# Three sequences of cross-attention prepared in consecutive steps inside the end of self-attention, and the second pipeline started one step earlier

## The chip, the cores and the metric

The kernel runs on one core of a Trainium2 chip. The metric is the time of one execution on the device in microseconds (us). The engines are PE (matrix products), ACT (activations and copies), DVE (vector work), POOL (elementwise work and gathers), and SP, which here issues DMAs. Each works through its own list of instructions in order; semaphores tie the lists together, so a waiting instruction holds up everything behind it on its engine.

## The reference

One decoder layer over 16 sequences of 128 tokens, model width 256: causal self-attention with 16 query heads and one shared key/value head, cross-attention with 32 heads of 8 over a context of width 128 with a rotary turn of queries and keys, and a mixture of 16 experts (4 per token) with a shared expert.

```python
x = x + attn(layernorm(x), q_w, k_w, v_w, o_w, ...)                 # self, causal
q = rope(layernorm(x) @ Wq, pos);  k, v = split(ctx @ Wkv);  k = rope(k, pos)
x = x + softmax(q @ k.T / sqrt(8)) @ v @ Wout + bout                # cross
x = x + routed_experts(layernorm(x)) + sigmoid(h @ sh_gate_w) * shared(h)
```

## The kernel before

`attention` runs two hand-written pipelines over the 16 sequences, self and cross, and then `mixture` runs the experts behind a barrier of all engines. The order of every engine's work is fixed by the code: `attention` counts a step t from -7 upward, and in each step every engine first issues self-attention's share for t and then cross-attention's share for its own step c = t - BEHIND. Before the change BEHIND is 19. Self-attention ends at t = 17. Cross-attention runs from c = -8 to c = 34; it treats half a sequence's heads (16 of 32) in each step, so a sequence b takes two steps, c = 2b and c = 2b + 1.

Self-attention's PE work in a step, in order: `shifted(t)` (L480, scores of sequence t with the row maximum already subtracted), `turn_max(t+1)` (L488), `values(t-1)` (L498), `scores(t+2)` (L519 and L524, unshifted scores from which DVE takes the maxima, L380), the transposes of the output of t-2 (L543), of the row sums (L558), the output projection of t-2 (L564) and the projections of t+4 (L575 to L580). From t = 12 on the last of these is empty, from t = 14 on `scores` too.

Cross-attention prepares a sequence b in these stages, before the change at these steps:

- SP loads its context, `b_ctx` (L654), at c = 2b - 8, and DVE takes the statistics (L696, L699) in the same step.
- DVE normalises it into `b_xn` (L711) at c = 2b - 7, and PE transposes `b_xn` and `b_ctx` (L884, L885) at the end of that step. ACT copies the result into `b_xcT` (L769).
- PE projects queries and keys (L862, L863) into the PSUM bank `mid` at c = 2b - 6.
- DVE multiplies them by the rotary tables (`b_by_cos`, `b_by_sin`, L705) at c = 2b - 5, POOL adds these up into `b_rot` (L680, L681), and SP moves `b_rot` in 8 DMAs (L665) into the operand stack `b_qk`.
- PE computes the scores (`scores`, L833) of half h at c = h - 3, DVE takes their maxima (L718, L719), PE turns them (L796), ACT copies them (`b_mT`, L745), SP moves them into `b_qk` (L658), and PE computes the shifted scores (L788) of half h at c = h. ACT exponentiates these (L736).

The transposes (L884) write the PSUM bank that the shifted scores overwrite, so `shifted` waits for the copy `xcT_done`. In self-attention the function `crossed(t)` says how many of these copies `shifted(t)` has to wait for.

Of the kernel before, what the change touches and what calls it, by code (L numbers as in the profile page):

```python
# [34 lines left out]

BEHIND = 19

# [242 lines left out]
def self_attention(nc, g, tmp):  # L280
# [49 lines left out]
    def crossed(t):  # L330

        return (t - 1 - BEHIND + 7) // 2 + 1

# [132 lines left out]
    def tensor(pe, c):  # L466
# [70 lines left out]
        b = c - 2  # L537
# [48 lines left out]
def cross_attention(nc, io, g, before, tmp):  # L586
# [40 lines left out]

    FIRST, LAST = -8, NH + 2
    STACK = 16 * 8
# [20 lines left out]
    def sync(sp, c):  # L650
        b = batch(c + 8)
        if b is not None:
# [3 lines left out]
        if b is not None:  # L656
            sp.wait_ge(mT_out, b + 1)
            sp.dma_start(qk[HD_B:P:32, b % SL, :, 0, :], mT[:, b % 2, :]).then_inc(mrow_in[b % 2], 16)  # L658
        b = batch(c + 5)
        if b is not None:  # L660
# [6 lines left out]
    def gpsimd(pool, c):  # L667
        b = batch(c + 8)
        if b is not None:
# [17 lines left out]
    def vector(dve, c):  # L687
        b = batch(c - 4)
        if b is not None:
            dve.wait_ge(out_done, b + 1)  # L690
            dve.wait_ge(ob_added, b + 1)
            nc.vector.tensor_tensor(x[:, b, :], mid[:, 0:D], x[:, b, :], ALU.add).then_inc(x_added, 1)
        b = batch(c + 8)
        if b is not None:
# [4 lines left out]
            nc.vector.bn_aggr(mv[:, b % 2, :], stats[:, b % 2, :]).then_inc(ln_aggr, 1)  # L699
        b = batch(c + 5)  # L700
# [6 lines left out]
        b = batch(c + 7)  # L707
        if b is not None:
# [22 lines left out]
    def scalar(act, c):  # L731
# [34 lines left out]
        b = batch(c + 7)  # L766
        if b is not None:
            act.wait_ge(trx_done, b + 1)
            nc.scalar.copy(xcT[:, b % 4].rearrange("p k t -> p (k t)"), s2[:, 1, 0, 0:3 * P]).then_inc(xcT_done, 1)  # L769

    def tensor(pe, c):
# [43 lines left out]
        def scores(h, c):  # L815
# [31 lines left out]
        if b is not None:  # L847
# [3 lines left out]
            last.then_inc(tb_done, 1)  # L851
        b = batch(c + 6)
        if b is not None:
            pe.wait_ge(xcT_done, b + 1)
            need(pe, x_added, (c - 4) // 2 + 1)
            if b == 0:
                pe.wait_ge(before["qkv_out"], NB)
                pe.wait_ge(g["ready"]["permuted"], 7)
                pe.wait_ge(g["ready"]["wb_in"], 48)
            for part in range(2):  # L860
                for k in range(KC):
                    nc.tensor.matmul(mid[:, 2 * P * part:2 * P * part + P], g["wqB"][:, k, part, :], xcT[:, b % 4, k, :], start=(k == 0), stop=(k == KC - 1))  # L862
                last = nc.tensor.matmul(mid[:, 2 * P * part + P:2 * P * part + 2 * P], g["wkB"][:, part, :], xcT[:, b % 4, KC, :], start=True, stop=True)  # L863
            last.then_inc(proj_done, 1)
        b = batch(c - 3)
        if b is not None:
# [5 lines left out]
            last.then_inc(trO_done, 1)  # L872
        b = batch(c + 7)
        if b is not None:
            pe.wait_ge(xn_done, b + 1)
            pe.wait_ge(ctx_in[b % 2], 16 * (b // 2 + 1))
            if half(c):
                pe.wait_ge(exp_done, 2 * c + 2)
            if c < 0:
                pe.wait_ge(before["exp_done"], 2 * min(c + BEHIND + 1, NB))  # L880
                pe.wait_ge(before["xnT_done"], NB)
            need(pe, v_out, min((c + 1) // 2, NB - 1) + 1)
            for k in range(KC):
                nc.tensor.transpose(s2[:, 1, 0, P * k:P * k + P], xn[:, b % 2, P * k:P * k + P], g["ident"][:])  # L884
            nc.tensor.transpose(s2[:, 1, 0, 2 * P:3 * P], ctx[:, b % 2, :], g["ident"][:]).then_inc(trx_done, 1)  # L885
        b = batch(c - 3)
# [764 lines left out]
```

## Time and profile before

| | us |
|---|---|
| three runs | 737.21, 741.32, 750.63 (median 741.32) |
| the profiled execution | 732.41 |
| its span, first to last instruction | 730.6 |
| attention, up to the start of `mixture`'s first products | about 391 of the span |
| PE busy over the span | 668.4 (91%) |

In the trace, the last full steps of self-attention start with L480 at 123.13 (t = 11), 130.77, 139.85, 148.61 and 157.90 (t = 15); the first shifted scores of cross-attention (c = 0) start at 185.50 and those of c = 2 at 200.15. Times below are us from the start of the span. A row of instructions is: start, length, engine, line, operation, output<-inputs, count, and in brackets the idle time of the engine before it with what ended it. "PEclk" is the clock granted to PE as a share of full speed: 1.00 is 2.4 GHz, 0.50 is 1.2 GHz.

### The profile page before, as it was taken

Reading aid. Unit: us, or ns where it says so; the run is one execution under the profiler, and the core shown is the slowest. Engines: PE = TensorE matmul, PEld = TensorE weight load, DVE = VectorE, ACT = ScalarE, POOL = GpSimd, SP = SyncE. Lnnn points to the kernel's source line nnn. Section 1 sums busy time; section 2 is a strip of 40 time slices with the busy share of each in tenths; the row PEclk is TensorE's granted clock in tenths of the full one; section 3 lists DMA queues with packets and bytes.
Section 4 is the critical chain, followed back from the end, with each engine's and each line's share of the span. In section 5 each row is a group of like instructions: output and inputs, shape, how many; then the busy total and the mean of one; then the engine's idle time right before and its main releaser. Section 6 shows DMA issues by size and latency. Waiting matters only on the chain. (4 is left out here: it accounts for less than half of the span.)

```text
span 730.6 us, 18365 instructions
## 1 busy us (share of the span) xinstructions
PE 668.4 (91%) x6839; PEld 511.6 (70%) x6839; DVE 379.7 (52%) x814; ACT 287.1 (39%) x646; POOL 326.4 (45%) x421
## 2 busy tenths in 40 slices
PE   4799999876899999999875899899999999999997
PEld 4677777545787878787752588667777777777885
DVE  3566654436466666665417899643222222222678
ACT  1455555431244444444533622133433333333321
POOL 2357644343112121211004532567777777776332
PEclk9999999989699999999976999999999999999999
DMA  7000000001121111111006891133333333332871
GB/s 211 14 14 10 10 10 14 14 16 26 21 35 29 34 29 33 30 33 25 11 2 205 220 253 33 32 93 102 106 104 101 102 107 103 102 102 88 286 254 43
DMA packets 49556, 55.85 MB, mean 76 GB/s; under 512 B 8462, under 2 KB 43776, under 8 KB 49472
## 3 DMA queue, kind: packets, MB, share of 16 engines
q1 hardware_dynamic: 39124, 33.16, 17.0%
q0 software_dynamic: 7584, 20.72, 8.9%
q8 instruction: 59, 0.97, 0.6%
q10 hardware_dynamic: 2764, 0.80, 0.5%
q14 instruction: 25, 0.20, 0.1%
HBM read 34.34 MB, written 14.55 MB: 67 GB/s over the span
## 5 line engine op out<-in xcount | busy, mean ns | idle before, releaser
L1555 PE MATMUL s<-wx,routed_out 128*128 x316 | 109.4, 469 | 0.3 <-issue 0.3
L1405 DVE TENSOR_TENSOR routed_out<-s,routed_out 128x176 f32<-128x176 f32 x79 | 27.0, 342 | 142.3 <-ACT routed_out L1252 142.1
L736 ACT ACTIVATE b_pt<-s 128x1024 f32<-128x1024 f32 x64 | 63.5, 1020 | 76.4 <-PE s L788 76.4
L1193 POOL DMA_INDIRECT slot_rows<-stage,dest x79 | 78.1, 989 | 28.9 <-issue 19.8
L1166 POOL DMA_INDIRECT routed_in<-normed_rows,token x79 | 77.2, 977 | 24.0 <-issue 20.6
L1574 PE MATMUL last<-wx,routed_out 88*128 x316 | 81.5, 380 | 0.6 <-DVE routed_out L1410 0.6
L718 DVE TENSOR_REDUCE b_mx<-s 128x8 f32<-128x1024 f32 x32 | 39.2, 1224 | 70.8 <-PE s L833 70.8
L1555 PEld LDWEIGHTS s<-wx,routed_out 128*128 128x128 f32 x316 | 54.8, 193 | 18.2 <-issue 1.7
L1174 POOL TENSOR_TENSOR h_full<-h_full,silu_gate 128x512 f32<-128x512 f32 (+1 forms) x24 | 34.8, 1450 | 69.4 <-ACT h_full L1233 69.4
L1574 PEld LDWEIGHTS last<-wx,routed_out 88*128 88x128 f32 x316 | 53.6, 190 | 5.6 <-issue 1.4
L1258 ACT COPY stage<-last 128x256 f32<-128x256 f32 x79 | 29.4, 372 | 61.5 <-PE last L1574 61.5
L680 POOL TENSOR_TENSOR b_rot<-b_by_cos,b_by_sin 128x256 f32<-128x256 f32 x16 | 12.4, 775 | 91.7 <-DVE b_by_cos L705 84.2
L1252 ACT ACTIVATE routed_out<-s 128x176 f32<-128x176 f32 x79 | 25.1, 318 | 63.6 <-PE s L1555 63.6
L380 DVE TENSOR_REDUCE a_mx<-s 128x8 f32<-128x1024 f32 x16 | 19.6, 1223 | 56.6 <-PE s L524 56.6
L833 PE MATMUL s<-b_qk 8*128 8x128 f32 x1024 | 39.4, 292 | 8.1 <-ACT b_pt L736 4.3
L1499 PE MATMUL s<-sd,h_full 128*128 128x256 f32 (+1 forms) x192 | 45.7, 382 | 0.7 <-POOL h_full L1174 0.7
L833 PEld LDWEIGHTS s<-b_qk 8*128 8x128 f32 x1024 | 33.9, 194 | 15.9 <-issue 12.3
L1428 DVE SCALAR_TENSOR_TENSOR x_sb<-wx,share,x_sb 128x256 f32<-128x256 f32 x64 | 37.7, 607 | 11.9 <-DMA wx<-slot_rows 10.2
L1499 PEld LDWEIGHTS s<-sd,h_full 128*128 128x128 f32 (+1 forms) x192 | 35.5, 189 | 6.9 <-POOL h_full L1174 1.8
L788 PE MATMUL s<-b_qk 9*128 9x128 f32 x1024 | 38.8, 289 | 1.6 <-DVE b_mx L718 1.0
L788 PEld LDWEIGHTS s<-b_qk 9*128 9x128 f32 x1024 | 32.7, 192 | 8.8 <-issue 5.9
L719 DVE TENSOR_REDUCE b_mx<-s 128x8 f32<-128x1024 f32 x32 | 38.9, 1214 | 0.0
(271 smaller groups left out, 1387.7 us busy)
## 6 DMA issues: line engine op xcount, KB each, us to landing
wx<-slot_rows SPq DMA_DIRECT2D x16, 512.0 KB, 8.8
b_qk<-b_rot SPq DMA_DIRECT2D x128, 32.0 KB
wx<-in_w_gate SPq DMA_DIRECT2D x4, 528.0 KB
wx<-in_w_up SPq DMA_DIRECT2D x4, 528.0 KB
wx<-in_w_down SPq DMA_DIRECT2D x4, 528.0 KB
x_sb<-in_x SPq DMA_DIRECT2D x4, 512.0 KB, 6.4
normed_rows<-stage SPq DMA_DIRECT2D x4, 512.0 KB, 3.6
out<-x_sb SPq DMA_DIRECT2D x16, 128.0 KB, 3.5
```

Of the source, the lines that this page charges most:

```text
L718: nc.vector.tensor_reduce(rows[:, 0:2], s2[:, 0].rearrange("p a (n k) -> p a n k", n=4), AX.X, ALU.max).then_inc(max_done, 1)
L719: nc.vector.tensor_reduce(rows[:, 2:4], s1[:].rearrange("p a (n k) -> p a n k", n=4), AX.X, ALU.max).then_inc(max_done, 1)
L736: nc.scalar.activation(pt[:, c % 2, u].rearrange("p h q -> p (h q)"), s2[:, u].rearrange("p a n -> p (a n)"), ACT.Exp, scale=HD_B ** -0.5) ...
L788: last = nc.tensor.matmul(second_bank(i)[:, P * n:P * n + P], pair[:, 1, :], pair[:, 0, :], start=(n == 0), stop=(n == 3))
L833: last = nc.tensor.matmul(first_bank(i)[:, P * n:P * n + P], pair[:, 0, :], pair[:, 1, :], start=(n == 0), stop=(n == 3))
L1166: nc.gpsimd.indirect_dma_start(out=xg[:, n % RING, :], out_offset=None, in_=normed_rows[:, :], in_offset=bass.IndirectOffsetOnAxis(ap=toke ...
L1174: nc.gpsimd.tensor_tensor(h[0:r, u % 2, :], h[0:r, u % 2, :], sg[0:r, u % 2, :], ALU.mult).then_inc(h_done, 1)
L1193: nc.gpsimd.indirect_dma_start(out=slot_rows[:, :], out_offset=bass.IndirectOffsetOnAxis(ap=dest[:, n:n + 1].bitcast(U32), axis=0), in_=ys ...
L1428: last = nc.vector.scalar_tensor_tensor(x[:, b, :], yb[:, b, D * j:D * j + D], share[:, j, b:b + 1], x[:, b, :], ALU.mult, ALU.add)
L1499: last = nc.tensor.matmul(ps, h[0:r, u % 2, cols], sd[0:r, q, :], start=(q == 0 and i % 2 == 0), stop=(q == NCH - 1 and i % 2 == 1))
L1555: last = nc.tensor.matmul(s2[:, n % 2, 0, 0:2 * FE], xT[:, n % 2, P * k:P * k + P], wx[:, bass.ds(e, 1), 2 * FE * k:2 * FE * k + 2 * FE].r ...
L1574: last = nc.tensor.matmul(last2[:, n % 2, 0:D], hT[0:FD, n % 2, P * k:P * k + P], wx[0:FD, bass.ds(e, 1), col:col + D].rearrange("p a n -> ...
```

## The change

The first AHEAD = 3 sequences of cross-attention go through the preparation one a step, and BEHIND becomes 18, so that the whole of cross-attention stands one step earlier. `projected(b)` gives the step in which sequence b is projected: -6, -5, -4 for the first three and then 0, 2, 4, ... `front(c)` is the inverse. In steps t:

| | before | after |
|---|---|---|
| context of b = 0, 1, 2, 3 loaded | 11, 13, 15, 17 | 10, 11, 12, 16 |
| transposed (L884, after the change L798) | 12, 14, 16, 18 | 11, 12, 13, 17 |
| projected (L862, after L881) | 13, 15, 17, 19 | 12, 13, 14, 18 |
| rotary products on DVE, sums on POOL, 8 DMAs | 14, 16, 18, 20 | 13, 14, 15, 19 |
| first scores (L833, after L865), c = -3 | 16 | 15 |
| first shifted scores (L788, after L820), c = 0 | 19 | 18 |

The transposes of the first three sequences now stand in the middle of self-attention's PE step, where its own transposes of `a_xn` stood; that of b = 3 is the first thing of c = -1. The projection of b = 3 at c = 0 stands ahead of the scores. Each projection newly waits for `sin_done` of the sequence before, because both use `mid`. From b = 4 on, statistics (with the small POOL work on them) and normalisation stand one step c earlier than they did, on steps of the other parity; the steps c from 2 on hold the same PE work as before.

```diff
-BEHIND = 19
+BEHIND = 18
+AHEAD = 3
+def projected(b):
+    return b - 2 * AHEAD if b < AHEAD else 2 * (b - AHEAD)
+def front(c):
+    return next((b for b in range(NB) if projected(b) == c), None)
...
     def crossed(t):
-        return (t - 1 - BEHIND + 7) // 2 + 1
+        return sum(projected(b) - 1 <= t - 1 - BEHIND for b in range(NB))
...
+        elif c - BEHIND < -1:
+            g["cross"]["turn_x"](pe, c - BEHIND)
...
-    FIRST, LAST = -8, NH + 2
+    FIRST, LAST = -2 * AHEAD - 3, NH + 2
...
     def sync(sp, c):
-        b = batch(c + 8)
+        b = front(c + 2)
         if b is not None:
             need(sp, trx_done, b - 1)
             sp.dma_start(ctx[:, b % 2, :], io["ctx"][b]).then_inc(ctx_in[b % 2], 16)
...
-        b = batch(c + 5)
+        b = front(c - 1)
...
     def vector(dve, c):
...
-        b = batch(c + 8)
+        b = front(c + 3)
             dve.wait_ge(before["x_added"], b + 1)
...
-        b = batch(c + 5)
+        b = front(c - 1)
             dve.wait_ge(proj_done, b + 1)
...
-        b = batch(c + 7)
+        b = front(c + 2)
             dve.wait_ge(rstd_done, b + 1)
...
+    def turn_x(pe, c):
+        b = front(c + 1)
+        if b is None:
+            return
+        pe.wait_ge(xn_done, b + 1)
+        pe.wait_ge(ctx_in[b % 2], 16 * (b // 2 + 1))
...
+        def project(b, c):
...
             pe.wait_ge(xcT_done, b + 1)
+            need(pe, sin_done, b)
...
+        if c == -1:
+            turn_x(pe, c)
         shifted(c)
         turn_max(turned(c))
         values(c - 1)
+        if c == 0:
+            project(front(c), c)
         scores(c + 3, c)
...
+        if c != 0:
+            project(front(c), c)
...
+        if c >= 0:
+            turn_x(pe, c)
```

Three places of the order. On PE, from the transposes of the row sums of step t = 14 to the first shifted scores of t = 15, before:

```order
L558 MATMUL last<-ident,a_sums 128x128 [waits a_sums_out]
L558 MATMUL last<-ident,a_sums 128x128 x3
L564 MATMUL s<-woT,a_oT 128x256 [waits a_oT_done]
L564 MATMUL s<-woT,a_oT 128x256
L884 MATMUL s<-ident,b_xn 128x128 [waits a_exp_done,a_xnT_done,ctx_in1,b_s_xn_done]
L884 MATMUL s<-ident,b_xn 128x128
L885 MATMUL s<-ident,b_ctx 128x128
L480 MATMUL s<-a_q,a_k 128x512 [waits a_oT_done,a_xnT_done,a_x_added,a_exp_done,b_s_xcT_done,a_max_done,mrow_in1]
```

and after:

```order
L571 MATMUL last<-ident,a_sums 128x128 [waits a_sums_out]
L571 MATMUL last<-ident,a_sums 128x128 x3
L577 MATMUL s<-woT,a_oT 128x256 [waits a_oT_done]
L577 MATMUL s<-woT,a_oT 128x256
L881 MATMUL last<-b_xcT,wqB 128x128 [waits b_s_sin_done,b_s_xcT_done]
L881 MATMUL last<-b_xcT,wqB 128x128
L882 MATMUL last<-b_xcT,wkB 128x128
L881 MATMUL last<-b_xcT,wqB 128x128 x2
L882 MATMUL last<-b_xcT,wkB 128x128
L491 MATMUL s<-a_q,a_k 128x512 [waits a_oT_done,a_xnT_done,a_x_added,a_exp_done,b_s_xcT_done,a_max_done,mrow_in1]
```

The transposes of b = 1 (L884) have gone from here to the middle of t = 12, and the projection of b = 2 stands here, with its wait for `b_s_sin_done`, the rotary products of b = 1.

On SP, up to the first move of turned maxima `b_mT` (L658, after L671), before (L654 loads `b_ctx`, L665 moves `b_rot`), from the context of b = 2 on:

```order
L654 DMA b_ctx<-in_ctx 128x128 [waits b_s_trx_done]
L665 DMA b_qk<-b_rot 4x8x256 [waits b_s_rot_done]
L665 DMA b_qk<-b_rot 4x8x256 x3
L665 DMA b_qk<-b_rot 4x8x256 [waits b_s_rot_done]
L665 DMA b_qk<-b_rot 4x8x256 x3
L654 DMA b_ctx<-in_ctx 128x128 [waits b_s_trx_done]
L658 DMA b_qk<-b_mT 4x8x128 [waits b_s_mT_out]
```

and after (L667, L678), from the first move of b = 1's `b_rot` on:

```order
L678 DMA b_qk<-b_rot 4x8x256 [waits b_s_rot_done]
L678 DMA b_qk<-b_rot 4x8x256 x3
L678 DMA b_qk<-b_rot 4x8x256 [waits b_s_rot_done]
L678 DMA b_qk<-b_rot 4x8x256 x3
L678 DMA b_qk<-b_rot 4x8x256 [waits b_s_rot_done]
L678 DMA b_qk<-b_rot 4x8x256 x3
L678 DMA b_qk<-b_rot 4x8x256 [waits b_s_rot_done]
L678 DMA b_qk<-b_rot 4x8x256 x3
L667 DMA b_ctx<-in_ctx 128x128 [waits b_s_trx_done]
L671 DMA b_qk<-b_mT 4x8x128 [waits b_s_mT_out]
```

The last `b_ctx` row in each is the context of b = 3. Before, it stood behind the 8 moves of b = 1; now it stands behind these and the 8 of b = 2, and ahead of `b_mT`.

On PE, the steps c = -1 and the start of c = 0, before:

```order
L796 MATMUL s<-nident,b_mx 128x128 [waits b_s_max_done]
L833 MATMUL s<-b_qk 128x128 [waits b_s_mT_out,b_s_max_done,qk_in1]
L833 MATMUL s<-b_qk 128x128 x15
L884 MATMUL s<-ident,b_xn 128x128 [waits a_xnT_done,a_exp_done,b_s_v_out,ctx_in1,b_s_xn_done]
L884 MATMUL s<-ident,b_xn 128x128
L885 MATMUL s<-ident,b_ctx 128x128
L788 MATMUL s<-b_qk 128x128 [waits b_s_v_out,b_s_max_done,b_s_xcT_done,b_mrow_in0,a_x_added]
L788 MATMUL s<-b_qk 128x128 x15
L833 MATMUL s<-b_qk 128x128 [waits b_s_exp_done,b_s_mT_out,b_s_max_done]
```

and after:

```order
L798 MATMUL s<-ident,b_xn 128x128 [waits a_xnT_done,a_exp_done,b_s_v_out,ctx_in1,b_s_xn_done]
L798 MATMUL s<-ident,b_xn 128x128
L799 MATMUL s<-ident,b_ctx 128x128
L828 MATMUL s<-nident,b_mx 128x128 [waits b_s_max_done]
L865 MATMUL s<-b_qk 128x128 [waits b_s_mT_out,b_s_max_done,qk_in1]
L865 MATMUL s<-b_qk 128x128 x15
L820 MATMUL s<-b_qk 128x128 [waits b_s_v_out,b_s_max_done,b_s_xcT_done,b_mrow_in0,a_x_added]
L820 MATMUL s<-b_qk 128x128 x15
L881 MATMUL last<-b_xcT,wqB 128x128 [waits b_s_sin_done,b_s_xcT_done]
L881 MATMUL last<-b_xcT,wqB 128x128
L882 MATMUL last<-b_xcT,wkB 128x128
```

The transposes of b = 3, with their wait for `ctx_in1`, have gone from behind the scores to the head of the step, ahead of the turning of the maxima, and the projection of b = 3 has gone ahead of the scores of c = 0.

## Rows read from the trace of the kernel before

**Rows 1.** Stretches: bounds, length, busy us of each engine (count), PEclk, DMA.

```profile
123.13:130.77 7.64, 7.61 (x102) 5.43 (x101) 3.41 (x6) 3.86 (x9) 2.43 (x4) 1.00 0.04 10
130.77:139.85 9.08, 6.54 (x89) 3.82 (x88) 3.97 (x8) 4.34 (x10) 3.89 (x7) 1.00 0.07 17
139.85:148.61 8.76, 8.74 (x96) 5.34 (x96) 3.06 (x5) 3.03 (x5) 2.43 (x4) 0.81 0.04 10
148.61:157.90 9.29, 5.11 (x40) 2.66 (x40) 3.27 (x9) 3.39 (x6) 4.61 (x9) 0.99 0.00 1
157.90:166.29 8.39, 8.11 (x46) 4.78 (x46) 1.19 (x4) 2.84 (x4) 3.12 (x6) 0.61 0.22 39
166.29:185.50 19.21, 12.45 (x151) 9.28 (x151) 11.37 (x20) 2.78 (x8) 5.74 (x10) 0.90 0.16 28
185.50:194.55 9.05, 7.83 (x79) 6.93 (x79) 3.80 (x5) 2.37 (x4) 0.74 (x2) 0.50 0.10 21
194.55:200.15 5.60, 4.57 (x103) 3.76 (x102) 2.94 (x5) 2.56 (x4) 2.15 (x3) 0.94 0.05 13
200.15:212.23 12.08, 11.68 (x226) 9.81 (x226) 7.87 (x12) 5.74 (x10) 2.90 (x5) 1.00 0.18 33
```

**Rows 2.** Timeline of PE, steps t = 12 to 14.

```profile
135.02 0.60 PE L558 MATMUL last<-ident,a_sums 128*128 128x128 f32 x4
...
138.64 0.44 PE L884 MATMUL s<-ident,b_xn 128*128 128x128 f32 x2 [1.86 <-DVE b_xn L711]
...
147.18 0.61 PE L862 MATMUL last<-b_xcT,wqB 128*128 128x128 f32 x4
...
152.91 1.13 PE L564 MATMUL s<-woT,a_oT 128*128 128x256 f32 x4
156.70 0.44 PE L884 MATMUL s<-ident,b_xn 128*128 128x128 f32 x2 [2.66 <-DVE b_xn L711]
```

**Rows 3.** Timeline of PE, t = 16 to the first shifted scores of cross-attention.

```profile
172.25 0.44 PE L884 MATMUL s<-ident,b_xn 128*128 128x128 f32 x2 [1.55 <-DVE b_xn L711]
...
178.35 0.49 PE L796 MATMUL s<-nident,b_mx 128*128 128x128 f32 x2 [0.51 <-DVE b_mx L719]
181.91 2.09 PE L833 MATMUL s<-b_qk 8*128 8x128 f32 x32 [3.07 <-DMA b_qk<-b_rot]
...
185.50 2.09 PE L788 MATMUL s<-b_qk 9*128 9x128 f32 x32 [0.67 <-ACT b_xcT L769]
```

**Rows 4.** Timeline of SP's DMA queue.

```profile
134.29 1.53 SPq L654 DMA_DIRECT2D b_ctx<-in_ctx  x1
...
157.25 5.32 SPq L665 DMA_DIRECT2D b_qk<-b_rot  x8
162.62 0.45 SPq L654 DMA_DIRECT2D b_ctx<-in_ctx  x1
```

**Rows 5.** DMA issues from 133, 142 and 161 on; last column us to landing.

```profile
b_ctx<-in_ctx SPq DMA_DIRECT2D x1, 64.0 KB, 3.0
b_ctx<-in_ctx SPq DMA_DIRECT2D x1, 64.0 KB, 1.9
b_ctx<-in_ctx SPq DMA_DIRECT2D x1, 64.0 KB, 4.0
```

**Rows 6.** Timeline of DVE.

```profile
138.18 0.40 DVE L711 TENSOR_SCALAR b_xn<-x_sb,b_mv,b_rstd 128x256 f32<-128x256 f32 x1
...
155.04 0.68 DVE L705 TENSOR_TENSOR b_by_cos<-last,rope 128x512 f32<-128x512 f32 x1
155.64 0.68 DVE L705 TENSOR_TENSOR b_by_sin<-last,rope 128x512 f32<-128x512 f32 x1
...
166.03 0.42 DVE L696 BATCH_NORM_STATS2 b_stats<-x_sb 128x6 f32<-128x256 f32 x1
...
175.94 1.22 DVE L718 TENSOR_REDUCE b_mx<-s 128x8 f32<-128x1024 f32 x1 [0.16 <-PE s L833]
```

**Rows 7.** Timeline of ACT, the copy of the first turned maxima.

```profile
178.88 0.26 ACT L745 COPY b_mT<-s 32x128 f32<-32x128 f32 x1 [1.90 <-PE s L796]
```

More of the change, by code:

```diff
@@ L692, in vector @@
             nc.vector.tensor_tensor(x[:, b, :], mid[:, 0:D], x[:, b, :], ALU.add).then_inc(x_added, 1)
-        b = batch(c + 8)
+        b = front(c + 3)
         if b is not None:
@@ L699, in vector @@
             nc.vector.bn_aggr(mv[:, b % 2, :], stats[:, b % 2, :]).then_inc(ln_aggr, 1)
-        b = batch(c + 5)
+        b = front(c - 1)
         if b is not None:
@@ L706, in vector @@
                                         g["rope"][:, table, b, :].unsqueeze(1).broadcast_to([P, 4, P]), ALU.mult).then_inc(done, 1)
-        b = batch(c + 7)
+        b = front(c + 2)
         if b is not None:
@@ L765, in scalar @@
             nc.scalar.copy(oT[:, b % 2].rearrange("p k t -> p (k t)"), s2[:, 1, 1, 0:D]).then_inc(oT_done, 1)
-        b = batch(c + 7)
+        b = front(c + 1)
         if b is not None:
@@ L769, in scalar @@
             nc.scalar.copy(xcT[:, b % 4].rearrange("p k t -> p (k t)"), s2[:, 1, 0, 0:3 * P]).then_inc(xcT_done, 1)
+    def turn_x(pe, c):
+        b = front(c + 1)
+        if b is None:
+            return
+        pe.wait_ge(xn_done, b + 1)
+        pe.wait_ge(ctx_in[b % 2], 16 * (b // 2 + 1))
+        if half(c):
+            pe.wait_ge(exp_done, 2 * c + 2)
+        if c < 0:
+            pe.wait_ge(before["exp_done"], 2 * min(c + BEHIND + 1, NB))
+            pe.wait_ge(before["xnT_done"], NB)
+        need(pe, v_out, min((c + 1) // 2, NB - 1) + 1)
+        for k in range(KC):
+            nc.tensor.transpose(s2[:, 1, 0, P * k:P * k + P], xn[:, b % 2, P * k:P * k + P], g["ident"][:])
+        nc.tensor.transpose(s2[:, 1, 0, 2 * P:3 * P], ctx[:, b % 2, :], g["ident"][:]).then_inc(trx_done, 1)
+    g["cross"]["turn_x"] = turn_x
     def tensor(pe, c):
@@ L834, in scores @@
             last.then_inc(s1_done, 1)
+        def project(b, c):
+            if b is None:
+                return
+            pe.wait_ge(xcT_done, b + 1)
+            need(pe, sin_done, b)
+            need(pe, x_added, (c - 4) // 2 + 1)
+            if b == 0:
+                pe.wait_ge(before["qkv_out"], NB)
+                pe.wait_ge(g["ready"]["permuted"], 7)
+                pe.wait_ge(g["ready"]["wb_in"], 48)
+            for part in range(2):
+                for k in range(KC):
+                    nc.tensor.matmul(mid[:, 2 * P * part:2 * P * part + P], g["wqB"][:, k, part, :], xcT[:, b % 4, k, :], start=(k == 0), stop=(k == KC - 1))
+                last = nc.tensor.matmul(mid[:, 2 * P * part + P:2 * P * part + 2 * P], g["wkB"][:, part, :], xcT[:, b % 4, KC, :], start=True, stop=True)
+            last.then_inc(proj_done, 1)
+        if c == -1:
+            turn_x(pe, c)
         shifted(c)
@@ L851, in tensor @@
             last.then_inc(tb_done, 1)
[L852 to L864, printed above, removed]
+        if c != 0:
+            project(front(c), c)
         b = batch(c - 3)
@@ L872, in tensor @@
             last.then_inc(trO_done, 1)
[L873 to L885, printed above, removed]
+        if c >= 0:
+            turn_x(pe, c)
         b = batch(c - 3)
```

## The prediction

> **What bounds the kernel now.** I read the stretches [rows 1] first: length against busy time, then the clock. PE is busy 7.61 of 7.64 us in t = 11, the last full step of self-attention, so there a PE instruction is worth its length. Between 130.77 and 200.15 it is not: busy shares fall to 6.54 of 9.08, 5.11 of 9.29 and 12.45 of 19.21, and the granted clock falls to 0.81, 0.61, 0.90 and 0.50. The change works on this stretch alone, 77.02 us from the start of t = 11 (123.13) to the start of c = 2 (200.15). After it the two pipelines' PE order is the old one, and `mixture` starts behind a barrier, so what is won or lost here goes to the end of the kernel unchanged. The PE timeline [rows 2, 3] says what the idle time waits for: the normalised rows `b_xn` of b = 0, 1, 2 (1.86, 2.66 and 1.55 us), the moves of `b_rot` of b = 1 (3.07) and the copy `b_xcT` of b = 3 (0.67).
>
> **What the change removes.** The transposes of b = 0 to 2 now stand a step behind the normalisation, in mid-step: 1.86 + 2.66 + 1.55 us of waits go, and with them the wait of `shifted` for the copy that followed. The wait of 3.07 for `b_rot` goes too, since that data is moved two steps before its scores. What matters is what is late next, so I walk the new order from 123.13, at full clock first, with the old lengths.
>
> t = 11. 7.64 [rows 1] plus the transposes of b = 0, 0.4 (0.44 by [rows 2]), plus a new wait. In the old t = 12 SP issued the context at 134.29 [rows 4], 3.52 after the step's start at 130.77, behind the moves of `a_q`; the place where the transposes will stand comes at 135.02, at 4.25 [rows 2]. The new t = 11 has the same pattern. That first load took 3.0 to land [rows 5], the slowest of the two issued into a short queue, and its own issue took 1.53 where others take 0.45 [rows 4]; the other took 1.9. For the first load I take 3.0, so it waits 3.52 + 3.0 - 4.25 = 2.3. Sum 10.3.
>
> t = 12. From 130.77 PE was through with its step at 138.64 - 1.86 = 136.78, so 6.0; transposes of b = 1, 0.4; its context with 1.9 to land waits 3.52 + 1.9 - 4.25 = 1.2; the projection of b = 0, 148.61 - 147.18 = 1.43 [rows 1, 2]. Sum 9.0.
>
> t = 13. The projection of b = 1 now waits for `sin_done` of b = 0, and DVE makes those products after the maxima, the residual and the normalisation of the output. DVE was through with these at 138.18, 7.4 after the start [rows 6]; the two products take 155.64 + 0.68 - 155.04 = 1.3. So the projection starts at 8.7, where PE is ready at 6.4: a new wait of 2.3 with `shifted(14)` queued behind it and the exponentials behind that. Sum 8.7 + 1.4 = 10.1.
>
> t = 14. The same wait for b = 1. The products ended at 156.32 in the old step, 7.7 after 148.61 [rows 6]; PE's output projection was through at 152.91 + 1.13 = 154.04 [rows 2]. Wait 2.3, sum 9.1.
>
> t = 15 to the end of its output projection: 154.04 - 148.61 = 5.4, no projection behind it.
>
> From there to c = 0 a chain decides that does not run over PE. DVE: the residual to the end of the products, 156.32 - 154.04 = 2.3, plus statistics of b = 3, 0.5 [rows 6], so 2.8. POOL and SP: first move of `b_rot` of b = 2 at 157.25, 0.9 later; 8 moves take 5.3; then the context of b = 3, which behind 8 moves takes 4.0 to land [rows 4, 5]. That is 13.0. The transposes of b = 3 head the step c = -1 and wait for it, and behind them stand the turned maxima and the scores. Transposes 0.4, turning and copy 178.88 + 0.26 - 178.35 = 0.8 [rows 3, 7], scores 1.1 (half of the 2.09 at the low clock, [rows 3]), the first maxima 1.2 and hand-over [rows 6]: 16.8. Up to the transposes PE has less to do than 13.0: of its 12.45 busy in 166.29 to 185.50 [rows 1], 2.1 are the last scores, 1.4 a projection and 1.1 these transposes; 7.8 stay, with short waits about 9. So PE stands idle there for about 4.
>
> c = 0 and 1. Shifted scores 1.1, projection 1.4 (it lies in the time of the exponential that the scores wait for), scores 1.1, first maxima 1.3; then c = 1 at 5.60 [rows 1], 5.2 at full clock. Sum 10.1.
>
> Together 10.3 + 9.0 + 10.1 + 9.1 + 5.4 + 16.8 + 10.1 = 70.8 against 77.0: 6.2 less at full clock.
>
> **The clock.** The old 77.0 contain low-clock time: 8.76 for t = 13 where the same work makes 6.0 + 1.4 = 7.4 (1.3), and 8.39 for t = 15 where it makes 5.4 + 1.4 = 6.8 (1.6); c = 0 ran at 0.50 throughout [rows 1]. Each drop followed idle PE time, of 1.86, 2.66 and 3.07 us [rows 2, 3]. The new order has idle times of 2.3, 1.2, 2.3, 2.3 and 4 at the same spacing, so I charge the same two drops, 2.9, and one at c = -1. With scores, shifted scores and half a projection at half speed the last costs 1.0 + 1.0 + 0.7 = 2.7; if it lasts through c = 0 as it did, 1.7 more. Likeliest sum: -6.2 + 2.9 + 2.7 = -0.6 us. Bounds: -6.2 with no drop, -6.2 + 2.9 + 4.4 = +1.1 with the old one.
>
> Here the Trainium skill bears, in "TensorE: Matmul & The Clock Gate", section "HAM oscillation — how this bites in real kernels": waits for a DMA between short bursts of matmuls re-throttle PE, so that each burst starts cold. The trace agrees that each drop followed a wait (1.86, 2.66, 3.07 us). It speaks against the change, which puts two DMA waits where there were none, and gives the slower rival below. "DMA: Bandwidth & Descriptors", "Anatomy of one DMA", puts the fixed cost of a transfer at about 2.0 us; by that page, as an estimate, the first context would wait 1.3 instead of 2.3 and the sum would be -1.6. The row says 3.0, and I go by it.
>
> **What costs nothing.** The scores of half 0 stand in t = 15, where PE has 4 us to spare. Statistics and normalisation of later sequences change steps by 0.5 us on a DVE that is busy 7.87 of 12.08 [rows 1]. The move of `a_mT` in t = 14 stands behind the 8 moves of `b_rot` of b = 0 now; these end at 8.7 + 0.9 + 5.3 - 10.1 = 4.8 after the step's start, and its data is wanted at 9.1.
>
> **Rivals.** A: PE keeps its clock, because the gaps are spread over mid-step. Then the sum is -6.2, 735.1. For it: two of the gaps are 1.2 and below 2.3; against it: 1.86 was enough. B, slower: the gaps of t = 11 to 14, one in each step, keep the clock low through all of them. At 1.3 to 1.6 a step (t = 12 to 15) that is 5.8, and 4.4 for c = -1 to 1: -6.2 + 10.2 = +4.0, 745.3. It decides once low clock costs over 6.2. C: the contexts in t = 11 and 12 take the 4.0 of a full queue. That adds 1.0 + 2.1, so +2.5, 743.8; against it, only `a_q` moves stand ahead of them. That the order is not moved as told is excluded by the rows of the order.
>
> **How the numbers follow.** The profiled execution took 732.41, below all three runs (737.21 to 750.63, median 741.32); I put the sum on the median: 741.32 - 0.6 = 740.7. Chances: 0.55 for it, A 0.2, B 0.2, C 0.05. The runs spread 2%, so about 2% (15 us) is what can be told from no change, and no case reaches it. The range runs from A to B, 735 to 745, and 3 on either side for the shift of a median of such runs: 732 to 748. Faster by over 2%: 0.03; slower: 0.02.
>
> **What the new profile would show.** PE waits for DMA `b_ctx` at the transposes (L798) in t = 11 and 12, and about 4 us at c = -1; it waits for DVE's `b_by_sin` at L881 in t = 13 and 14, about 2.3 each; the wait of 3.07 for `b_rot` is gone; granted clock below 1 in t = 13 or 14 and at c = -1 and 0. The steps' lengths should be 10.3, 9.0, 10 to 11.5 and 9 to 10.5. The forecast is wrong if contexts land before PE is there, if the third clock drop doesn't come, or if the steady steps of 12.08 us for two, which I take as unchanged, are not.

## The result and the profile after

The changed kernel took 748.02 us (median of 4 runs, 744.58 to 749.6) against 739.62 for the kernel before; the ratio is 1.0133 (95% interval 1.0083 to 1.0184). Its profiled execution took 749.6, span 747.8. Forecast were 740.7 and a gain of 0.6: the kernel is slower, and the time lies at the upper end of the range of 732 to 748, just outside it. The forecast had put at about 2% what a few runs can tell from no change; with all later runs of both kernels the means are 5.5 us apart, with a standard error of 0.9, so the sign is shown and the size is smaller than in this first comparison. Ratios here and below leave out, for both kernels, the executions more than 1.5% above the fastest of their kernel; medians, means and lengths hold all of them.

The stretches of the changed kernel that answer to [rows 1]: steps t = 11 to 14, t = 15 to the start of c = 0, c = 0 and 1, c = 2 and 3.

```profile
128.47:139.07 10.60, 7.93 (x105) 5.74 (x104) 4.86 (x11) 5.18 (x14) 4.64 (x9) 1.00 0.05 13
139.07:147.83 8.76, 8.76 (x100) 5.73 (x100) 3.09 (x5) 3.46 (x6) 3.22 (x6) 0.81 0.09 25
147.83:159.03 11.20, 8.41 (x100) 5.96 (x99) 4.98 (x9) 3.34 (x6) 4.52 (x7) 0.92 0.02 4
159.03:169.88 10.85, 8.23 (x49) 4.40 (x49) 2.21 (x5) 2.94 (x5) 3.83 (x6) 0.77 0.14 23
169.88:193.62 23.74, 14.75 (x170) 9.90 (x170) 10.95 (x20) 4.98 (x11) 6.01 (x11) 0.88 0.17 30
193.62:210.66 17.04, 15.65 (x179) 12.77 (x180) 6.66 (x10) 4.93 (x8) 2.84 (x5) 0.50 0.05 10
210.66:227.76 17.10, 16.86 (x226) 14.30 (x226) 7.99 (x12) 5.78 (x10) 2.84 (x5) 0.67 0.10 19
```

The PE timeline of the changed kernel, the rows that answer to [rows 2, 3]:

```profile
134.05 0.41 PE L798 MATMUL s<-ident,b_xn 128*128 128x128 f32 x2 [1.16 <-issue]
139.07 1.14 PE L491 MATMUL s<-a_q,a_k 17*128 17x512 f32 x8 [1.51 <-ACT b_xcT L782]
...
156.67 0.73 PE L881 MATMUL last<-b_xcT,wqB 128*128 128x128 f32 x4 [2.79 <-DVE b_by_sin L718]
...
168.37 0.68 PE L881 MATMUL last<-b_xcT,wqB 128*128 128x128 f32 x4 [2.43 <-DVE b_by_sin L718]
...
188.30 0.66 PE L798 MATMUL s<-ident,b_xn 128*128 128x128 f32 x2 [4.26 <-issue]
...
193.62 2.09 PE L820 MATMUL s<-b_qk 9*128 9x128 f32 x32 [1.49 <-issue]
```

And SP's queue with the landing of the context of b = 3 (the last row, from the view of DMA issues), which answers to [rows 4, 5]:

```profile
131.99 0.58 SPq L667 DMA_DIRECT2D b_ctx<-in_ctx  x1
...
169.13 15.00 SPq L678 DMA_DIRECT2D b_qk<-b_rot  x16
184.17 0.44 SPq L667 DMA_DIRECT2D b_ctx<-in_ctx  x1
```

```profile
b_ctx<-in_ctx SPq DMA_DIRECT2D x1, 64.0 KB, 4.0
```

The waits for `b_xn` and `b_rot` are gone. In their place stand waits for the context (1.16), for ACT's copy (1.51), for the rotary products (2.79, 2.43) and for the context of b = 3 (4.26: issued at 184.17 behind 16 moves, landed 4.0 later, just ahead of the transposes at 188.30). The rows of the two waits for a context say "issue", that is, they name no releaser; the landing times do. From the start of t = 11 to c = 0 that is 65.15 us against 62.37. Then comes what the forecast had not: the four steps c = 0 to 3 take 34.14 instead of 26.73, with PE busy for 32.51 of them, at a granted clock of 0.50 and 0.67. At t = 11 the changed kernel already stands 5.3 us behind (128.47 against 123.13), though PE's order up to there is the same in both.

### The profile page after: what moved, and what is told of

It reads as the page before. It is cut to its first block and busy times, and to the rows that moved or that the text cites. A ratio compares the mean times of both kernels' runs of the same rounds, so it can differ in the third digit from the quotient of the medians.

```text
span 747.8 us, 18369 instructions
## 1 busy us (share of the span) xinstructions
PE 684.4 (92%) x6839; PEld 524.5 (70%) x6839; DVE 376.8 (50%) x814; ACT 286.9 (38%) x646; POOL 326.1 (44%) x421
## 5 line engine op out<-in xcount | busy, mean ns | idle before, releaser
L731 DVE TENSOR_REDUCE b_mx<-s 128x8 f32<-128x1024 f32 x32 | 39.2, 1224 | 81.7 <-PE s L865 81.6
L684 POOL TENSOR_TENSOR b_rstd<-b_mv,ln_eps 128x1 f32<-128x1 f32 x16 | 3.2, 198 | 126.2 <-DVE b_mv L712 126.2
L865 PE MATMUL s<-b_qk 8*128 8x128 f32 x1024 | 41.2, 301 | 4.7 <-ACT b_pt L749 2.9
L865 PEld LDWEIGHTS s<-b_qk 8*128 8x128 f32 x1024 | 35.5, 203 | 12.8 <-issue 11.8
L820 PE MATMUL s<-b_qk 9*128 9x128 f32 x1024 | 41.2, 302 | 2.9 <-issue 1.5
L1459 DVE SCALAR_TENSOR_TENSOR x_sb<-wx,share,x_sb 128x256 f32<-128x256 f32 x64 | 37.8, 609 | 11.8 <-DMA wx<-slot_rows 10.1
L820 PEld LDWEIGHTS s<-b_qk 9*128 9x128 f32 x1024 | 34.8, 203 | 10.7 <-issue 9.1
L436 ACT ACTIVATE a_pt<-s 128x1024 f32<-128x1024 f32 x32 | 32.4, 1017 | 21.8 <-PE s L491 21.8
```

What stands on the lines that cost most here:

```text
L436: nc.scalar.activation(pt[:, c % 2, u].rearrange("p h q -> p (h q)"), s2[:, u].rearrange("p a n -> p (a n)"), ACT.Exp, scale=HD_A ** -0.5) ...
L731: nc.vector.tensor_reduce(rows[:, 0:2], s2[:, 0].rearrange("p a (n k) -> p a n k", n=4), AX.X, ALU.max).then_inc(max_done, 1)
L820: last = nc.tensor.matmul(second_bank(i)[:, P * n:P * n + P], pair[:, 1, :], pair[:, 0, :], start=(n == 0), stop=(n == 3))
L865: last = nc.tensor.matmul(first_bank(i)[:, P * n:P * n + P], pair[:, 0, :], pair[:, 1, :], start=(n == 0), stop=(n == 3))
L1459: last = nc.vector.scalar_tensor_tensor(x[:, b, :], yb[:, b, D * j:D * j + D], share[:, j, b:b + 1], x[:, b, :], ALU.mult, ALU.add)
```

## Experiments

Two measures are used beside the ratio. A span and its mean granted clock give the time at the low clock of that run: 2 x (1 - clock) x span, since the low level is half of the full one (747.8 and 0.934 give 98.7 us). Over all 196 executions whose clock is on record the span grows by 0.33 us per us of low-clock time, and each kernel lies on a line of its own, with a spread of about 1 us. Where that line meets no low-clock time is called the length at full clock. It lies beyond every run (the least low-clock time is 47 us), so only its differences between kernels are used, as differences at equal low-clock time. And each trace gives the stretch from t = 11 to c = 0 ("transition") and the one from c = 0 to c = 4; two or three numbers are two or three traces. All later runs stand in one table:

| kernel | runs | median, us | ratio to before (95%) | length at full clock | mean low-clock time | transition | c = 0 to 4 |
|---|---|---|---|---|---|---|---|
| before, all runs | 91 | 741.6 | | 711.5 | 85 | 62.4, 62.4 | 26.7, 33.7 |
| change, all runs | 20 | 745.9 | | 715.2 | 90 | 65.2, 64.6, 65.3 | 34.1, 31.8, 31.6 |
| e1, change again | 4 | 744.93 | 1.0138 (1.003 to 1.0245) | 714.0 | 93 | 64.6 | 31.8 |
| e2, context early | 10 | 743.18 | 1.0084 (1.0036 to 1.0133) | 712.1 | 89 | 60.7 | 31.9 |
| e3, 16 transposes | 4 | 743.95 | 1.0127 (1.001 to 1.0243) | 715.0 | 86 | 64.5 | 31.7 |
| e4, context and products early | 10 | 736.29 | 0.9992 (0.9954 to 1.0031) | 707.4 | 81 | 53.9 | 33.4 |
| e5, before again | 10 | 744.10 | 1.0071 (1.0009 to 1.0133) | 711.3 | 97 | 62.4 | 33.7 |
| e6, 40 transposes | 10 | 745.63 | 1.0081 (1.0027 to 1.0136) | 716.4 | 83 | 67.9 | 31.9 |
| e7, BEHIND = 19 | 5 | 757.68 | 1.0293 (1.0214 to 1.0373) | 716.6 | 116 | 67.8 | 32.0 |
| e8, all early | 4 | 726.59 | 0.9865 (0.979 to 0.9941) | 700.7 | 72 | 46.1 | 33.4 |
| e9, change again | 12 | 745.05 | 1.0087 (1.0046 to 1.0128) | 715.6 | 89 | 65.3 | 31.6 |
| e10, products early | 10 | 742.25 | 1.0004 (0.9961 to 1.0047) | 710.5 | 92 | 58.2 | 34.1 |
| e11, all early, projection behind | 4 | 719.30 | 0.9754 (0.9675 to 0.9832) | 700.4 | 57 | 46.1 | 26.8 |
| e12, before, normalised early | 10 | 739.46 | 0.9991 (0.9945 to 1.0038) | 707.5 | 92 | 55.3 | 34.2 |
| e13, change, projection behind | 10 | 744.88 | 1.0083 (1.0028 to 1.0138) | 715.3 | 87 | 65.8 | 33.9 |
| e14, e8 again | 4 | 728.17 | 0.9822 (0.9715 to 0.993) | 701.1 | 77 | 46.1 | 33.6 |
| e15, e11 again | 4 | 724.67 | 0.9708 (0.9585 to 0.9832) | 700.1 | 65 | 46.1 | 33.7 |

**e1, e5, e9: the two kernels again.** No edit. Theory L, in the expectations below, says that a long stretch at the low clock behind c = -1 belongs to the change and is its loss; theory W, that the waits it brought cost their length and no more.

> The changed kernel once more, unchanged, as the partner of the next three. Theory L (a long stretch at the low clock, set off by the idle PE at c = -1, is the loss): 1.010 to 1.018 of the kernel before again, and the trace again shows a granted clock near 0.5 from c = -1 for 15 us or more, while the low-clock stretch at 41 to 55 us of the first profile, in code that the change doesn't touch, is chance and need not come. Theory R (the loss is the chance of the clock in either kernel): ratio within 0.995 to 1.005 when both are run again, and no such stretch.

> The kernel before, unchanged, for a second trace of it. So far span against mean clock puts all runs on lines of one slope, about 0.31 us of span per us of low-clock time; the kernel before has 57 to 117 us of low-clock time in a run, its first trace 63. Theory L+W (the change adds about 4 us of waits, and about as much through more low-clock time): this trace has more low-clock time than the first, and part of it around c = 0 to 4 too, so that the 34 us of the changed kernel there are only partly its own. Theory L (the stretch is the change's own): around c = 0 there is again one stretch of 13.7 us or less and none after it. Ratio 0.996 to 1.004 in either case.

> The changed kernel a third time, for more pairs of span and mean clock. The kernel before, run as a study of its own, came out at 1.007 of itself, so a ratio of 1.013 alone doesn't size the change. By the lines fitted so far (slope 0.32 us of span per us at the low clock) the changed kernel is 3 to 4 us longer at equal low-clock time (715 against 711.5 at none) and its mean low-clock time is 93 us against 83 to 97. Theory W (waits only; the rest is chance): again 3 to 4.5 us longer at equal low-clock time, mean low-clock time within 80 to 97. Theory L+W: low-clock time above 92 again, ratio 1.010 to 1.016.

e5 settles most. The kernel before, in its second trace, transition and c = 0 to 4:

```profile
131.21:193.60 62.39, 51.56 (x519) 34.23 (x519) 26.36 (x49) 20.30 (x42) 22.16 (x38) 0.84 0.08 17
193.60:227.33 33.73, 31.67 (x405) 26.80 (x405) 14.79 (x21) 10.71 (x18) 5.84 (x11) 0.60 0.13 24
```

The transition is what it was (62.37), but c = 0 to 4 ran at 0.60 of the clock and took 33.73, as in the changed kernel. The second trace starts t = 11 at 131.21, 8 us later than the first. It is of a long execution (749.5), but e12 below, which is the kernel before with its statistics and normalisation one step earlier, has the same long stretch in an execution of 742.0. So neither the long stretch at the low clock nor the 5.3 us ahead of t = 11 are the change's own, and theory L is refuted as it stands. Of 17 traces only the first of the kernel before, the one I predicted from, and e11's pass c = 0 to 4 in under 31 us.

That does not say that the short stretch is rare in the kernel before, which has one trace of each kind. Over its 91 executions the low-clock time runs from 57 to 117 us, with 34 of them under 77; of the 20 executions of the changed kernel none is under 77. Twenty drawn at random from all 111 would leave out those 34 less than once in a thousand. So the change may well make executions with little low-clock time rarer. The first trace is one of the 34; in which steps the others save low-clock time no trace shows. Nor does the schedule alone decide it: e12, with the old one, has none under 77 in 10, and e6 and e13, with the new one, have 3 in 10 each.

Run as a study of its own the kernel before is 1.0071 of itself, so a ratio of under 1% proves little here, and the length at full clock has to say more. By it the change costs 3.7 us (715.2 against 711.5); by the transitions of three traces against two, 2.2 to 3.0. e1 and e9 repeat the change: e1 gave 1.0138, inside the range of theory L; e9 gave theory W's length (715.6) and low-clock time (89 us), with a ratio of 1.0087, below what more low-clock time should have made of it.

**e2, e10, e4: one wait after the other taken away.** e2 loads the context of b = 3 in t = 13; e10 runs the rotary products of b = 0 to 2 first in their steps; e4 does both.

```diff
 e2, sync
-        b = front(c + 2)
+        b = 3 if c == -5 else None if c == -2 else front(c + 2)
 e10, self-attention's vector(dve, c)
+        if c - BEHIND <= 0:
+            g["cross"]["turn_rope"](dve, c - BEHIND)   # by_cos, by_sin of front(c - BEHIND - 1)
 e10, cross-attention's vector(dve, c), in place of the products
+        if c > 0:
+            turn_rope(dve, c)
...
```

> The changed kernel with one move: the context of b = 3 is loaded in t = 13, ahead of all moves of b_rot, instead of in t = 16 behind them. The idle time of 4.26 us ahead of the transposes of b = 3 should go, and c = 0 should come about 4 us sooner after the end of the output projection of t = 15, since then the turned maxima decide. Theory L: the clock falls for a short time or not at all, and the kernel gains more than the wait, 8 to 12 us against the unchanged one (ratio to before 0.995 to 1.003). Theory W (the wait itself and no more is the loss): 4 us, ratio to before 1.006 to 1.010, with the long low-clock stretch still there.

> The changed kernel with one move: DVE's rotary products of b = 0 to 2 at the head of t = 13 to 15. The waits for sin_done (2.79 and 2.43) should go; moves of b_rot start sooner, and with the chain behind them the load of b = 3's context, which still stands behind 8 moves on SP. By lengths the two waits, 5.2, and 1 to 3 of the wait at c = -1: 711.5 to 708 at no low-clock time, against 715 for the change and 707.7 with the early context as well. If the moved products only shift the wait to a_mT behind b_rot's moves or to c = -1 (rival), 713 or more.

> The changed kernel with the early context of b = 3 and, besides, DVE's rotary products of b = 0 to 2 at the head of t = 13 to 15, ahead of self-attention's maxima, instead of behind them. The waits of 2.79 and 2.43 us of the projections for sin_done should go (PE's t = 13 near 8 us, t = 14 near 7.5 to 8), and the chain that ends in the moves of b_rot of b = 2 starts earlier. By lengths alone that is 4 us + 2.8 + 2.4 = 9 against the unchanged kernel; with theory L 12 to 18, ratio to before 0.985 to 0.997. Theory W: 9 us, ratio about 1.000.

Lengths at full clock: 3.1 less with the context, 4.7 less with the products, 7.8 less with both; the parts add up. In e2 the stretch from t = 15 to c = 0 takes 18.69 instead of 23.74; in e10 the steps t = 13 and 14 take 7.32 and 8.06 instead of 11.20 and 10.85:

```profile
150.25:157.57 7.32, 7.32 (x101) 5.29 (x100) 4.80 (x9) 3.34 (x6) 4.49 (x7) 1.00 0.03 8
157.57:165.63 8.06, 5.89 (x49) 3.81 (x49) 3.67 (x8) 2.91 (x5) 3.81 (x6) 1.00 0.22 38
```

e2 and e4 came out above what theory L wanted for them (1.0084 where it said 0.995 to 1.003, 0.9992 where it said 0.985 to 0.997), since c = 0 to 4 kept its low clock in both. Theory W gave 4 us for e2 and 9 for e4; 3.1 and 7.8 were measured. e10's length of 710.5 lies in the 708 to 711.5 that it was given.

**e3, e6: PE kept busy in the gaps.** Transposes of the identity that no result uses, 16 or 24 ahead of the wait for the context at c = -1, and in e6 also 7, 3, 3, 3 ahead of the shifted scores of c = 0 to 3.

```diff
 turn_x, its wait for ctx_in moved behind this
+        if c == -1:
+            for n in range(16):
+                nc.tensor.transpose(s2[:, 1, 0, 0:P], g["ident"][:], g["ident"][:])
```

> The changed kernel with 16 extra transposes of the identity on PE at c = -1, about 3.5 us at full clock, ahead of the wait for the context of b = 3; they write a part of PSUM that the real transposes overwrite. No wait is taken away and nothing is moved. Theory L: PE is busy in the gap, the clock stays up or falls for one short stretch, and the kernel is 5 to 10 us faster than the unchanged one. Theory W: no gain, or up to 1 us lost where the extra work is longer than the gap. If the clock stays low in spite of the filler, the drop comes from something other than this gap.

> The changed kernel with extra transposes of the identity on PE (no result uses them): 24 ahead of the wait for the context of b = 3 at c = -1, about 5.3 us at full clock, which fills the gap of 4.3 with 1 us to spare, and 7, 3, 3 and 3 ahead of the waits of the shifted scores of c = 0 to 3 (1.5, 0.8, 0.7 us idle). The gaps of t = 11 to 14 stay. If idle PE time at c = -1 to 3 sets off the low clock there, the stretches of 6.8 and 17.1 us at c = -1 to 4 that even the 16 extra transposes left should go, and the kernel is 4 to 7 us faster than the unchanged one in spite of 1 to 2 us of extra work: ratio to before 1.003 to 1.009. If the low clock comes from what PE runs in c = 0 to 3 (scores of 8 and 9 rows, no values and row sums yet), it stays, and the ratio is 1.012 to 1.018.

The PE timeline of e6, from the filling at c = -1 to the scores of c = 1:

```profile
185.31 2.78 PE L798 MATMUL s<-ident 128*128 128x128 f32 x24
189.82 0.44 PE L801 MATMUL s<-ident,b_xn 128*128 128x128 f32 x2 [1.72 <-DMA b_ctx<-in_ctx]
...
193.63 1.17 PE L825 MATMUL s<-b_qk 9*128 9x128 f32 x32 [0.51 <-DVE b_mx L731]
...
196.27 1.17 PE L870 MATMUL s<-b_qk 8*128 8x128 f32 x32
...
198.64 0.52 PE L818 MATMUL s<-ident 128*128 128x128 f32 x3 [0.57 <-issue]
199.09 1.53 PE L825 MATMUL s<-b_qk 9*128 9x128 f32 x32
...
203.14 2.09 PE L870 MATMUL s<-b_qk 8*128 8x128 f32 x32
```

Neither is faster at equal low-clock time (715.0 and 716.4 against 715.2), and c = 0 to 4 took 31.7 and 31.9 at clocks of 0.65 and 0.68. e6's ratio of 1.0081 lies in the range given for the case that idle PE sets off the low clock, but its trace and its length speak against that: it had 83 us of low-clock time on average where the change had 90. In e6 (rows above) the clock was full from t = 15 to the start of c = 0, 22.3 us, and through c = 0 (32 matmuls of scores in 1.17 us), and fell at 199.7 (the same in 2.09), where PE had been busy for 5.50 of the 6.07 us since c = 0 began and no wait in them was longer than 0.57. So the idle PE at c = -1 is not what sets off the low clock in c = 0 to 4. e6's gap was not wholly filled (1.72 us stayed). What does set it off stays open: no run changed what PE executes in these steps other than by the place of a projection and, in e6, the filling.

**e7: the step given back.** The changed kernel with BEHIND = 19.

```diff
-BEHIND = 18
+BEHIND = 19
```

> The changed kernel with BEHIND back at 19: the first three sequences one a step, but all of cross-attention one step later than in the change. The transition has a step more, in which PE has little to do, and the context of b = 3 still stands behind the 8 moves of b = 2 on SP. If the chain of DVE, POOL, SP and the context decides (my account), the step more costs what a step of the transition lasts, less the slack: 3 to 6 us against the change, ratio to before 1.016 to 1.022. If instead it is the step taken away that hurts, by piling waits on the last steps, the ratio falls to 1.000 to 1.008.

It is the slowest. The wait for the context of b = 3 stays (4.89), and the transition grows from about 65 to 67.8. By length at full clock the step is worth 1.4 us only, where I had 3 to 6; but the ratio of 1.0293 is above the 1.016 to 1.022 that I gave, as low-clock time is 116 us on average over 5 runs, against 90 in the change. The direction was right, the mechanism only a small part of it.

**e8, e14: every wait of the change taken away.** Besides e4's edits, the contexts of b = 0 and 1 load a step sooner, ACT's copy stands ahead of its copies of projections, and POOL's sums of `b_rot` stand at the head of their steps.

```diff
-        b = 3 if c == -5 else None if c == -2 else front(c + 2)
+        b = {-9: 0, -8: 1, -7: None, -5: 3, -2: None}.get(c, front(c + 2))
 self-attention's scalar(act, c), ahead of the copies of projections
+        if c - BEHIND < -1:
+            g["cross"]["copy_x"](act, c - BEHIND)
 self-attention's gpsimd(pool, c), first
+        if c - BEHIND <= 0:
+            g["cross"]["add_rot"](pool, c - BEHIND)
...
```

> The changed kernel with every wait that it brought taken apart: contexts of b = 0 and 1 loaded a step sooner and that of b = 3 in t = 13; ACT's copy b_xcT of b = 0 to 2 ahead of self-attention's copies of projections; the rotary products (DVE) and the sums b_rot (POOL) of b = 0 to 2 at the head of their steps, so that SP's moves of b_rot end before the moves of a_mT and b_mT. Against the variant with early context and early products (waits of 1.2 and 1.5 in t = 11, 1.4 in t = 15 and 2.4 ahead of the first shifted scores) 4 to 6 us should go by lengths: ratio to before 0.985 to 0.994 at equal low-clock time. If the length of the transition doesn't matter and only low-clock time does, the ratio stays at 0.997 to 1.003.

> The variant with everything early and the projection ahead of the scores at c = 0, unchanged, once more: 4 runs gave 65 to 77 us of low-clock time, mean 72. Theory P: 65 to 80 again, length at none 700 to 702. Theory C: it spreads over the same 50 to 80 as the variant with the projection behind.

```profile
122.22:168.35 46.13, 41.15 (x519) 28.83 (x519) 26.08 (x49) 19.84 (x42) 22.16 (x38) 1.00 0.13 28
168.35:201.79 33.44, 31.86 (x404) 26.52 (x405) 14.63 (x21) 10.71 (x18) 5.69 (x10) 0.60 0.08 15
```

The transition takes 46.13 against 62.37 and 65.15, at full clock throughout, though PE executes what it did (519 matmuls). Its low-clock time, 16 us in the changed kernel's transition, has gone with the waits. The length at full clock is 10.4 to 10.8 us below the kernel before. c = 0 to 4 is as long as ever, though the clock was full up to its start. Both runs of it are faster than the kernel before, 0.9865 and 0.9822, with the 1.0 outside their intervals (0.979 to 0.9941 and 0.9715 to 0.993).

**e11, e15, e13: the projection of b = 3 at c = 0 behind the scores**, as the kernel before had it; in the early variant (e11, e15) and in the change itself (e13).

```diff
-        if c == 0:
-            project(front(c), c)
         scores(c + 3, c)
...
-        if c != 0:
-            project(front(c), c)
+        project(front(c), c)
```

> The variant with everything early, but with the projection of b = 3 at c = 0 behind the scores, as the kernel before had it. If that place matters by lengths, scores of c = 0 wait about 1.2 us for the exponential and nothing covers it: 0.5 to 1.2 us longer at equal low-clock time (701.5 to 702.3). If the denser PE at c = 0 is what shortens the low-clock stretch, that stretch (27.3 us with the projection ahead) grows to over 30; if not, it stays at 17 to 27.

> The variant with everything early and the projection behind the scores at c = 0, unchanged, once more: 4 runs gave 50 to 71 us of low-clock time, mean 57. Theory P: mean below 62, median 718 to 722, ratio to before 0.970 to 0.978. Theory C: mean low-clock time 62 to 75, median 721 to 725.

> The changed kernel with one edit: the projection of b = 3 at c = 0 stands behind the scores again, as in the kernel before. Theory P (the projection ahead of the scores at c = 0 lengthens the low-clock stretch of c = 0 to 4): mean low-clock time falls from 91 to about 75 us, and by the slope of 0.32 the kernel is 4 to 5 us faster than the change, less 0.5 to 1 for the exponential that nothing covers: median near 741. Theory C (the 16 us between the two early variants were chance): low-clock time 85 to 95, length at none 715.5 to 717, median 744 to 747.

```profile
124.99:171.12 46.13, 41.15 (x519) 28.83 (x519) 26.10 (x49) 19.82 (x42) 22.14 (x38) 1.00 0.13 28
171.12:197.94 26.82, 24.15 (x405) 20.57 (x405) 14.60 (x21) 10.66 (x18) 5.67 (x10) 0.82 0.09 18
```

and e15, the same kernel once more:

```profile
169.59:203.32 33.73, 31.67 (x404) 26.80 (x405) 14.75 (x21) 10.70 (x18) 5.67 (x10) 0.60 0.08 15
```

By lengths the place is worth nothing (700.4 and 700.1 against 700.7 and 701.1; 715.3 against 715.2), so the uncovered exponential (1.23 in e11) costs no more than the cover. e11 met the short stretch again, with about 10 us at the low clock, where its two theories had over 30 or 17 to 27; e15 did not (33.7), at 0.60, behind a transition of the same length (46.12) and full clock. So one order of instructions with the same waits ahead of it makes either stretch. e13 (744.88, 87 us) and e15 (724.67, 65 us) came out, in median and low-clock time, as theory C (chance) had it. Mean low-clock time in the early variant is 57 and 65 with the projection behind, 72 and 77 with it ahead (4 runs each); in the change it is 87 against 90. Whether the place does something to the clock stays open. The kernel of e11 and e15 is the fastest of the study, 719.3 and 724.7.

**e12: another way to the same end.** The kernel before, statistics and normalisation one step earlier, nothing else moved.

```diff
-    FIRST, LAST = -8, NH + 2
+    FIRST, LAST = -9, NH + 2
 vector(dve, c); the statistics' follow-up on POOL likewise
-        b = batch(c + 8)     # bn_stats, bn_aggr
+        b = batch(c + 9)
-        b = batch(c + 7)     # b_xn
+        b = batch(c + 8)
 tensor(pe, c), projection
+            need(pe, sin_done, b)
```

> The kernel before (BEHIND = 19, two steps a sequence) with one move: statistics and normalisation of cross-attention one step earlier, and the wait of each projection for the products before it, which the old order implied. The waits of PE for b_xn (1.86, 2.66, 1.55) should go. By lengths 4 to 6 us less than before (706 to 708 at no low-clock time), with the wait of 3.07 for b_rot at c = -1 still there or longer. If the time of the transition is set by the chain that ends in b_rot of b = 1 and not by PE's waits (rival), 1 to 2 us.

c = 0 to 4 in its trace:

```profile
183.89:218.09 34.20, 32.13 (x405) 27.25 (x405) 14.74 (x21) 10.70 (x18) 5.67 (x10) 0.59 0.12 21
```

The waits for `b_xn` are worth 4.0 us of length (707.5 against 711.5, inside the 706 to 708 expected), the transition falls to 55.3. So 4.0 us were there to be had without the compressed schedule. Its median shows little of it (ratio 0.9991), with 92 us of low-clock time on average.

## Why the prediction was wrong

**Up to c = 0 its sum held.** It gave 10.3, 9.0, 10.1, 9.1 and 5.4 + 16.8 = 22.2 at full clock, 60.7, and charged 2.9 for two drops and 1.0 for slow scores: 64.6. Measured are 10.60, 8.76, 11.20, 10.85 and 23.74, together 65.15 (64.6 and 65.3 in the other traces), with two short drops, one in t = 12 (0.81) and one across t = 13 and 14 (0.92, 0.77). Single terms missed and partly made up for each other, which is luck. The first context landed in 2.0, not 3.0, so it cost 1.16 and not 2.3: its own issue took 0.58 here and 1.53 in the old trace, and from the end of the issue both took 1.4 to 1.5. Missed was ACT's copy of b = 0 behind the copies of the last projections, 1.51, though the order of ACT's code shows it. The second context cost nothing where the sum had 1.2, since that copy also held up the step. The waits for `sin_done` were 2.79 and 2.43 (2.3 each), the wait at c = -1 was 4.26 (about 4).

**The step that failed is the clock after c = 0.** Up to c = 0 the sum stood at 64.6, 2.2 above the old 62.37. Its whole gain came behind that: c = 0 and 1 at 10.1 and 1.7 of the drop, 11.8, where the old trace has 14.65. That is the term "1.0 + 1.0 + 0.7 = 2.7" for the drop at c = -1, against 4.4 in the old kernel, and the full-clock 10.1. Measured for c = 0 and 1 are 17.04, 14.95 and 14.89, and for c = 2 and 3, taken as unchanged at 12.08, 17.10, 16.87 and 16.75. From c = 0 to c = 4 the new kernel needs 34.14, 31.82 and 31.64, at granted clocks of 0.58 to 0.65, where the sum had 23.9. That is 8 to 10 us too little. The forecast gain of 2.8 in c = 0 and 1 did not come, and what was left is the loss up to c = 0. The bound of +1.1 "with the old one" was no bound either, since the old stretch of 13.7 us that it rested on is the short case, for either kernel.

**Behind it lies the reference.** My sum compared the new order with one trace whose low-clock time, 61 us of a range of 57 to 117, was near the least of 91 executions, and then put the difference on the median of runs that had more. The profiled 732.41 below all three runs was the sign, and I treated the gap as an offset. At equal clock my terms say 70.8 against 77.0 - 2.9 - 4.4 = 69.7, 1.1 us slower; measured are 2.2 to 3.7. "6.2 less at full clock" set a full-clock sum against a length with low-clock time in it.

**The rivals.** A (clock stays up) is refuted. B (slower) had the sign and nearly the size, 4.0 against 5.5 between the means of all runs (746.6 and 741.1), but not the mechanism: the clock was full in much of t = 11 to 14, so that its size was luck. C (contexts land in 4.0) holds for that of b = 3 alone, as the sum had it. The Trainium skill ("TensorE: Matmul & The Clock Gate", "HAM oscillation — how this bites in real kernels") says that waits for a DMA between short bursts of matmuls throttle PE again. The transition agrees, where removing the waits, of which only some were for a DMA, removed every drop (e8, clock 1.00); in c = 0 to 4 the clock is at 0.50 while PE is busy for 15.65 of 17.04 us, and in e6 it fell with no wait over 0.57 in the step before, so waits do not account for that stretch. The Trainium skill's fixed cost of about 2.0 us ("DMA: Bandwidth & Descriptors", "Anatomy of one DMA") is given there for transfers that GpSimd issues; the first context, issued by SP, landed in 2.0 in the changed kernel.

**Of the loss of 5.5 us** the new waits, less the old ones that went, explain 2.2 (traces) to 3.7 (lengths); that the waits are what costs is shown by taking them away one after the other. More low-clock time gives 1.7: 90.4 against 85.2 us, a difference of 5.2 with a standard error of 2.8. The means alone leave room for chance; that no execution of the changed kernel is among those with little low-clock time speaks for a real effect of the change. Its mechanism stays open.

## What to carry to other kernels

A step taken out of a pipeline's handover only pays if the chain through the other engines and the DMA queue shortens too: walk each queue (ACT's copies, DVE's order, SP's issues) for what now stands ahead of the new consumer, and move producers to the head of their steps. Before a sum is put on a trace, compare that trace's mean clock with the clocks of other runs; a fast trace of a kernel with a varying clock makes every change look worse, and a low-clock stretch that it has or lacks need not be a property of the code.

## What the runs showed of the hardware that I had not expected

The same program varies from 57 to 117 us of low-clock time between executions, and each us goes with 0.33 us of span, so the spread makes about 20 us. The same order with the same waits ahead of it (e11, e15) ran c = 0 to 4 at 0.82 and at 0.60 of the clock. In c = 0 to 4 the clock is low for 20 us or more in 15 of 17 traces, though PE is busy over 90% of that stretch; in the trace of the changed kernel it is at 1.00 again from 227 to 370 us. A load of 64 KB behind four short moves of `a_q` landed in 1.9 to 2.5 us where its own issue took 0.6 to 1.0, and in 2.7 to 3.4 where that took 1.3 to 1.75; right behind 8 or more moves of `b_rot`, whose issue takes 5.3 us for 8, it landed in 3.7 to 4.4.
